# The first expanding MLP folded into the linear attention of a four-stage network

### Which function is being tuned?

```python
def _mlp(x, W, b, g, be):
    return jax.nn.gelu(_ln(x @ W + b, g, be), approximate=False)   # over the 64 of a head
q, k, v = heads(x @ Wq), heads(x @ Wk), heads(x @ Wv)              # 12 heads of 64
q, k = elu(q) + 1, elu(k) + 1
for i in range(3):                                                 # pool pairs of tokens
    kc = _mlp(kc.reshape(b, H, -1, 2, D).mean(axis=3), ...pool[i])
    vc = vc.reshape(b, H, -1, 2, D).mean(axis=3)
kc = kc / sqrt(kc.shape[2])                                        # 18 pooled tokens
kv = einsum('bhnd,bhne->bhde', kc, vc)
out = einsum('bhnd,bhde->bhne', q, kv)
out = out / (sum(q * kc.sum(2)) + 1e-06)
for i in reversed(range(3)):                                       # stages 5, 4, 3 in the kernel
    out = _mlp(out, ...exp[i])
out = out.transpose(0, 2, 1, 3).reshape(b, n, H * D) @ Wo + bo
```

### What does the change do?

The first expanding MLP (stage 5) moves from `dispatch` to `linear_attention`. Its weights are multiplied into the value weights, so that the state already holds values times the MLP's matrix, and a 65th column in each head holds the scaled denominator: the squares of 65 columns, summed, give the variance with the denominator's part of it, and the division by the denominator falls away. The tiles are reordered: 32 hold one sequence's text each, and every ninth holds the image tokens of eight sequences, whose products use a quarter of the array each. Queries are projected for two tiles at once (256 columns), keys for four (512). In `dispatch` two MLPs are left, (4, 3), and both take their inverse roots from GpSimd. Input and output transfers follow the new order.

```diff
-def linear_attention(m, xT, wq, ksum, aT):
+def linear_attention(m, xT, wq, big, aT):
+                def product(i, a):
+                    n, k = group_at[i]
+                    b = text_of(i)
+                    if a == 0:
+                        pe.wait_ge(q_ok, unit_at[n, 2] + 1)
+                        if b is not None:
+                            pe.wait_ge(kv_ok, 2 * b + 2)
+                        if i >= 2:
+                            pe.wait_ge(z_ok, i - 1)
+                    to = y[:, i % 2, a, 0:HALF]
+                    pe.matmul(to, m.ones3[:], m.tiny3[:].rearrange("p h e -> p (h e)"), start=True, stop=False)
+                    for h in range(3 * a, 3 * a + 3):
+                        cols = slice(h % 3 * QW, (h % 3 + 1) * QW)
+                        if b is not None:
+                            mm = pe.matmul(to[:, cols], q[:, slot_of[n], h, k * P:(k + 1) * P], kv_at(b)[:, h, :],
+                                           start=False, stop=(h % 3 == 2))
+                        else:
+                            for j in range(8):
+                                rows = slice(32 * (j // 2), 32 * (j // 2) + 32)
+                                mm = pe.matmul(to[rows, cols], qi[:, h, j // 2, j % 2, :], kv_at(8 * (i // GROUP) + j)[:, h, :],
+                                               start=False, stop=(h % 3 == 2 and j % 2 == 1), tile_position=(0, 32 * (j // 2)))
+                    mm.then_inc(u_mm, 1)
+
+                def turn(i, a):
+                    if a == 0:
+                        pe.wait_ge(z_ok, i + 1)
+                    if 2 * i + a >= 1:
+                        pe.wait_ge(g_ok, 2 * i + a)
+                    for k in range(3):
+                        mm = pe.transpose(tp[:, k * P:(k + 1) * P], z[:, i % 2, 3 * a + k, :], m.ident[:])
+                    mm.then_inc(tp_ok, 1)
...
+                for i in range(NT + 1):
+                    due = list(units.get(i + 1, [])) if i < NT else []
+                    b = text_of(i + 1) if i + 1 < NT else None
+                    for a in range(2):
+                        if i < NT:
+                            product(i, a)
+                    for a in range(2):
+                        if i >= 1:
+                            turn(i - 1, a)
+                        if b is not None:
+                            state(b, a)
+                        if due:
+                            project(*due.pop(0))
+                    while due:
+                        project(*due.pop(0))
 
             @block.scalar
...
+                for i in range(NT + 1):
+                    for a in range(2):
+                        if i < NT:
+                            square(i, a)
+                    for a in range(2):
+                        if i >= 1:
+                            gelu(i - 1, a)
+                    for n, u in units.get(i + 1, []) if i < NT else []:
+                        exp(n, u)
+                act.wait_ge(g_ok, 2 * NT)
 
             @block.vector
...
+                for i in range(NT):
+                    b = text_of(i + 1) if i + 1 < NT else None
+                    if b is not None:
+                        diagonal(b, 0)
+                    total(i)
+                    if b is not None:
+                        diagonal(b, 1)
+                    for n, u in units.get(i + 1, []):
+                        elu(n, u)
+                    scale(i)
...
-                    if n == nm - 1:
-                        dve.wait_ge(ss_ok, q + 1)
-                        inverse_root(rs[:, q % 4, :], ss[:, q % 4, :])
-                    else:
-                        dve.wait_ge(rs_ok, pow_at[q] + 1)
+                    dve.wait_ge(rs_ok, q + 1)
...
-                        if n < nm - 1 and inside(j - 2 * n):
+                        if inside(j - 2 * n):
                             rsqrt(n, j - 2 * n)
...
-                dispatch(m, "d0", lambda i, k: aT[:, i, k, :], (5, 4, 3), HP,
+                dispatch(m, "d0", lambda i, k: aT[:, i, k, :], (4, 3), HP,
```

More of the change, by code:

```diff
@@ L39 @@
 HP = NH // 2
+GROUP = 9
 A0 = NH * HD
@@ L153, in _ @@
                 sp.dma_start(tok_b[:], ins["tok_b"]).then_inc(loaded, 16)
[L155 to L169, removed]
+                for g in range(4):
+                    sp.dma_start(h[:, GROUP * g:GROUP * g + 8, :],
+                                 ins["txt"][8 * g:8 * g + 8].rearrange("b n d -> n b d")).then_inc(h_text, 16)
+                sp.wait_ge(h_text, 64)
             @block.tensor
@@ L244, in compute @@
         link(dve.tensor_tensor(rest[:], braw[:], bmean[:].unsqueeze(2).to_broadcast([3, 6, HD]), ALU.subtract))
+        link(dve.tensor_scalar(trest[:, 0:HD], rest[:, 5, :], 1e-6, None, ALU.mult))
+        link(dve.memset(trest[:, HD:], 1e-6 * DEN_SCALE))
+        for k in range(3):
+            link(dve.tensor_copy(tpart[:, k], trest[:]))
+            link(dve.tensor_tensor(trest[:], trest[:], tpart[:, k], ALU.subtract))
+        link(dve.tensor_scalar(tsel[:], tpart[:, 0], m.ident[0:3, 0:1], None, ALU.mult))
+        for k in (1, 2):
+            link(dve.scalar_tensor_tensor(out=tsel[:], in0=tpart[:, k], scalar=m.ident[0:3, k:k + 1],
+                                          in1=tsel[:], op0=ALU.mult, op1=ALU.add))
+        for h in range(HP):
+            dve.tensor_copy(m.tiny3[:, h, :], tsel[:]).then_inc(done, 1)
         for k in range(3):
@@ L352, in keys @@
     with ExitStack() as c:
-        ex = m.sb(c, "k_exp", [P, 2, HP, N])
-        kf = m.sb(c, "k_feat", [P, 2, HP, N])
-        ps = m.psum(c, "k_ps", [P, 2, 2, 512])
+        W = 4 * P
+        ex = m.sb(c, "k_exp", [P, 4, W])
+        kf = m.sb(c, "k_feat", [P, 4, W])
+        ps = m.psum(c, "k_ps", [P, 4, W])
         loaded, mm_ok, exp_ok, min_ok, k_ok, kp_ok = m.sems(c, "ky", "loaded mm_ok exp_ok min_ok k_ok kp_ok")
-        proj = lambda s: ps[:, s, :, 0:3 * N]
+        work = [(t, h) for t in range(NT // 4) for h in range(HP)]
         with m.nc.Block() as block:
@@ L377, in _ @@
                 pe.wait_ge(loaded, 16)
[L379 to L383, removed]
+                for n, (t, h) in enumerate(work):
+                    if n >= 4:
+                        pe.wait_ge(k_ok, n - 3)
+                    for k in range(2):
+                        mm = pe.matmul(ps[:, n % 4, :], wk[:, k, h * P:(h + 1) * P], xT[0:DC, 4 * t:4 * t + 4, k, :],
+                                       start=(k == 0), stop=(k == 1))
+                    mm.then_inc(mm_ok, 1)
@@ L385, in _ @@
             @block.scalar
             def _(act):
[L387 to L392, removed]
+                for n in range(len(work)):
+                    act.wait_ge(mm_ok, n + 1)
+                    if n >= 4:
+                        act.wait_ge(k_ok, n - 3)
+                    act.activation(ex[:, n % 4, :], ps[:, n % 4, :], ACT.Exp).then_inc(exp_ok, 1)
@@ L394, in _ @@
             @block.vector
             def _(dve):
[L396 to L402, removed]
+                for n, (t, h) in enumerate(work):
+                    s = n % 4
+                    dve.wait_ge(exp_ok, n + 1)
+                    dve.tensor_scalar(ex[:, s, :], ex[:, s, :], 1.0, None, ALU.min).then_inc(min_ok, 1)
+                    dve.wait_ge(min_ok, n + 1)
+                    dve.scalar_tensor_tensor(out=kf[:, s, :], in0=ps[:, s, :], scalar=0.0, in1=ex[:, s, :],
@@ L407, in elu @@
                                       ALU.add).then_inc(kp_ok, 1)
-                pipelined(dve, B, 2, (0, elu))
-                dve.wait_ge(kp_ok, B)
+                dve.wait_ge(kp_ok, len(work))
 def fill(m, sp, layer, first, last):
@@ new lines, with tile_of, text_of, kv_at @@
+QW = 2 * HD + 2
+HALF = HP // 2 * QW
+VROW = HP * QW
+def tile_of(b):
+    return GROUP * (b // 8) + b % 8
+def text_of(i):
+    return 8 * (i // GROUP) + i % GROUP if i % GROUP < 8 else None
+def linear_attention(m, xT, wq, big, aT):
+    tiles = list(range(NT))
+    groups = []
+    for i in tiles:
+        if i % GROUP < 8 and i % GROUP % 2:
+            groups[-1].append(i)
+        else:
+            groups.append([i])
+    group_at = {i: (n, k) for n, t in enumerate(groups) for k, i in enumerate(t)}
+    texts = [n for n, t in enumerate(groups) if len(t) == 2]
+    slot_of = {n: texts.index(n) % 2 for n in texts}
+    units = {0: []}
+    for i in tiles:
+        n, k = group_at[i]
+        if n + 1 < len(groups):
+            units[i + 1] = [(n + 1, u) for u in ((0, 1, 2) if len(groups[n]) == 1 else ((0, 1), (2,))[k])]
+        else:
+            units[i + 1] = []
+    unit_at = {}
+    for n, u in [(0, 0), (0, 1), (0, 2)] + [x for i in tiles for x in units[i + 1]]:
+        unit_at[n, u] = len(unit_at)
+    with ExitStack() as c:
+        ex = m.sb(c, "q_exp", [P, 2, 512])
+        q = m.sb(c, "q", [P, 2, HP, 2 * P])
+        qi = m.sb(c, "q_img", [P, HP, 4, 2, 32])
+        kv_in = m.sb(c, "kv_in", [NPOOL, 2, A0 + VROW])
+        sq = m.sb(c, "la_sq", [P, 2, NH, HD + 1])
```

(164 more changed lines are left out.)

316 lines of the change are left out of this document (116 added, 200 removed).

### What does the profiler show before the change?

The page is one execution under the profiler, slowest core; times in us unless marked ns, Lnnn a source line. Parts: engine busy times, 40 slices in busy tenths (PEclk is TensorE's granted clock), DMA queues, the critical chain, the costliest instruction groups (busy, mean ns, idle before and its releaser), DMA issues. The chain is left out here.

```text
span 3062.8 us, 54181 instructions
## 1 busy us (share of the span) xinstructions
PE 2541.7 (83%) x14441; PEld 2012.6 (66%) x14442; DVE 1745.5 (57%) x4741; ACT 1119.4 (37%) x2283; POOL 912.7 (30%) x1109
## 2 busy tenths in 40 slices
PE   4996699958887887619999999985787766999996
PEld 2975599946776666507767676752676555777773
DVE  6785366635566666635555555549898653333335
ACT  2264233314444444313333333331675122333332
POOL 0043111133335555552222222220234561222220
PEclk6996799978888888759999999995898558999995
DMA  4973200059411111131111111115001311111104
GB/s 139 307 207 106 74 14 13 13 165 307 141 29 40 40 40 50 49 115 46 48 46 46 46 46 48 47 50 166 7 1 39 125 55 38 37 37 36 37 30 143
DMA packets 203196, 231.70 MB, mean 76 GB/s; under 512 B 18589, under 2 KB 186303, under 8 KB 202331
## 3 DMA queue, kind: packets, MB, share of 16 engines
q1 hardware_dynamic: 180540, 184.73, 20.9%
q0 software_dynamic: 21888, 44.97, 4.3%
q10 hardware_dynamic: 640, 0.39, 0.1%
HBM read 86.24 MB, written 143.36 MB: 75 GB/s over the span
## 5 line engine op out<-in xcount | busy, mean ns | idle before, releaser
L1369 PE MATMUL x0hps<-big,x0xT 96*128 (+1 forms) x1280 | 475.6, 493 | 0.0
L1340 POOL DMA_INDIRECT expert_out<-x0y,x0at x160 | 155.5, 972 | 492.8 <-issue 274.2
L1369 PEld LDWEIGHTS x0hps<-big,x0xT 96*128 96x128 f32 (+1 forms) x1280 | 218.8, 191 | 94.0 <-issue 2.0
L908 PE MATMUL d0y<-mlp_w,big 128*128 128x128 f32 x1296 | 240.3, 331 | 0.0
L1228 POOL TENSOR_TENSOR d0rs<-d0ss,half 128x12 f32<-128x12 f32 x72 | 164.6, 2285 | 239.3 <-DVE d0ss L1056 238.0
L1369 PE MATMUL x1hps<-w,x1xT 97*128 (+1 forms) x640 | 234.7, 489 | 0.0
L1064 DVE TENSOR_TENSOR d0z<-d0y,d0rs 128x768 f32<-128x768 f32 x108 | 103.4, 957 | 220.3 <-POOL d0rs L1228 219.1
L908 PEld LDWEIGHTS d0y<-mlp_w,big 128*128 128x128 f32 x1296 | 193.1, 224 | 44.6 <-issue 44.6
L1443 DVE TENSOR_SCALAR region<-x0hps 128x384 f32<-128x384 f32 x160 | 89.2, 557 | 202.5 <-PE x0hps L1369 202.5
L993 ACT ACTIVATE d0sq<-d0y 128x384 f32<-128x384 f32 x216 | 106.2, 492 | 241.0 <-PE d0y L908 238.4
L1389 PEld LDWEIGHTS x0yps<-w,big 128*128 128x128 f32 x960 | 164.4, 189 | 44.2 <-issue 1.8
(11 more groups left out here) (405 smaller groups left out, 5423.5 us busy)
## 6 DMA issues: line engine op xcount, KB each, us to landing
slot_rows<-empty SPq DMA_DIRECT2D x111, 772.0 KB, 10.3
x0xin<-slot_rows SPq DMA_DIRECT2D x160, 96.5 KB, 1.9
w<-in_w SPq DMA_DIRECT2D x3, 4608.0 KB, 13.6
ga0g<-expert_out SPq DMA_DIRECT2D x36, 384.0 KB, 3.6
big<-in_w SPq DMA_DIRECT2D x16, 576.0 KB, 4.3
x1xin<-slot_rows SPq DMA_DIRECT2D x80, 96.5 KB, 1.9
ga1g<-expert_out SPq DMA_DIRECT2D x36, 192.0 KB, 3.0
h<-h_in SPq DMA_DIRECT2D x1, 3456.0 KB, 9.6
```

The source lines that it names most:

```text
L908: mm = pe.matmul(y[:, q % 2, a, k * P:(k + 1) * P], src(i, 3 * a + k), m.mlp_w[:, mlps[n], :], start=False, stop=(k == 2))
L1340: pool.indirect_dma_start(out=m.ys, out_offset=bass.IndirectOffsetOnAxis(ap=at[:, s:s + 1], axis=0), in_=y[:, s % 2, :], in_offset=None).t ...
L1369: mm = pe.matmul(hps[:, s, half, 0:HW], xT[0:r, s, k, :], w1[0:r, e, k, half * HW:(half + 1) * HW], start=(k == 0), stop=(k == 1))
```

### How long did it take before?

| | |
|---|---|
| median of 3 runs | 3063.2 us (3060.44 to 3063.49) |
| profiled execution's own time | 3064.61 us |
| span of the profile | 3062.8 us |
| PE (TensorE matmul) busy | 2541.7 us, 83% |
| DVE (VectorE) busy | 1745.5 us, 57% |
| ACT (ScalarE) busy | 1119.4 us, 37% |
| POOL (GpSimd) busy | 912.7 us, 30% |
| queries projected in the linear attention | from 354.1 to 633.3 us |
| first to last dense matmul of the expanding MLPs | 647.3 to 1264.8 us |

### What was expected?

The prediction took both touched stages to be paced by TensorE or nearly so. From 3063 us it took 115 for the dispatch, added 60 for the linear attention and took 8 for embedding and gather: 3000 us, range 2935 to 3060.

### Faster or slower?

New time over old: 1.0191, so slower.

The changed kernel takes 3123.8 us (3115.69 to 3124.3), against 3062.6 us before in the same rounds: a ratio of 1.0191, interval 1.0178 to 1.0203. Its clock is lower as a whole: 0.812 of full speed, mean granted over the profiled execution, against 0.863.

The account below looks back on a forecast made before the run.

Parts of the forecast that it names:

- The dispatch gains about 115 us: Dispatch: one MLP of three goes, 143 us of TensorE; about 115 us expected, as the MLPs left wait on GpSimd.
- Each of the two MLPs left waits 2.3 us for a power on GpSimd: Dispatch: each remaining MLP waits for a 2.3 us GpSimd power between a sum and a scale that VectorE runs in order.
- TensorE's work in the linear attention is 300 to 320 us, against 285: Linear attention: denominator work goes, transposes (37 us), bias matmuls (20 us) and image products come: 300 to 320 us, against 285.
- the state products, put at 51 us: Linear attention: the state products were to stay near 51 us of TensorE.
- the bias matmuls, put at 20 us without a row: Linear attention: bias matmuls that come in with the moved MLP, 20 us of TensorE.
- Two table loads a tile, between the projection and the next product: Linear attention: ScalarE alternates gelu and exp; if their tables differ, two loads of 1.28 us a tile.
- 9.5 to 10 us a tile, so the stage grows by about 60 us: Linear attention: a tighter loop takes 9.5 to 10 us a tile instead of 8.1, adding about 60 us.
- the unlikely case: Linear attention: chain not overlapped, tile 11.5 us or more, some 125 us added, clock falls, kernel about 3075 us; slower 0.09.
- Embedding and gather give 8 us, the rest is unchanged: Embedding without its copy and gather without its statistics give some 8 us; everything else unchanged.

### Why was the prediction wrong?

It said 3000 us, with a range of 2935 to 3060; measured were 3124 us, slower than before. The main cause is TensorE's clock in the linear attention. The change made TensorE stand still there ahead of one tile's products in two or so, waiting for an elu (52 us in 19 waits, 2.7 us in the mean), and the granted clock of the stage fell from 0.97 to 0.63. With those waits filled by matmuls whose results nobody reads, and nothing else changed, the stage went from 504.5 to 398.4 us, its clock to 0.88, and the kernel from 3124 to 3019 us.

- **The dispatch gains about 115 us: 143 us of TensorE's work, less something for waits on GpSimd.** It gained 148. The direction was right, both terms were mis-sized. TensorE's busy time from the first to the last scaled row fell by 117 us (478.4 to 361.8), not 143: the 143 are a third of groups whose times overlap (all matmul groups of that stage add up to 564 us, and TensorE was busy for 503), and the clock was a little lower (0.83 against 0.85). Its idle time did not grow but fell by 31 us (103.6 to 72.2), as the MLP that left took its waits along.
- **Each of the two MLPs left waits 2.3 us for a power on GpSimd.** That is true of one root alone (2.4 us, and 2.3 us for the eleven VectorE instructions), not of the loop: with the last MLP's roots put back on VectorE the kernel took 3095.6 us, 28 us less. The power has to wait behind row sends of 1.0 us on GpSimd; that this and the lower clock that went with it are the 28 us is read from the trace and was not tried by itself.
- **TensorE's work in the linear attention is 300 to 320 us, against 285.** Right in direction and too large: at nearly full clock (0.94, waits filled and loads left out) it was 292.6 us. Single terms were too small all the same: the state products, put at 51 us, took 61.9 us there, and the bias matmuls, put at 20 us without a row, 24.5 us.
- **Two table loads a tile, between the projection and the next product.** Right: 69 loads of 1.28 us in 36 tiles. With none (the exponential computed as a square) the stage took 68 us less. The Trainium skill, ScalarE: Activation LUTs, Table sets: the hidden batching unit, asks to batch activations by set; the trace agrees, since exponential and gelu in turn cost a load each time.
- **9.5 to 10 us a tile, so the stage grows by about 60 us.** This is the step that failed. The figure is near what a tile takes at 2.4 GHz: between 499.4 and 520.1 us, where the clock was mostly full, two tiles took 20.6 us. The mean was 504.5 / 36 = 14.0 us, because the same instructions ran at 1.2 GHz for most of the stage (six of the state in 1.67 us instead of 0.93). The stage grew by 212 us. Of these, 149 us are TensorE's busy time (434.5 against 285.1), of which about 8 us are more work, and so about 141 us the same work at the lower clock; 61 us are standing still (68.5 us against 7), and the ends of the stretches make up the rest. The clock had been put only into the unlikely case, a tile of 11.5 us, the stage 125 us longer and a chance of 9 in 100, though the dispatch of the kernel before already showed 0.85 at 82% busy. The outcome was worse than that case, and with waits ahead of about every second tile only.
- **Embedding and gather give 8 us, the rest is unchanged.** The net was 4 us, out of larger parts: 10.6 us gained up to the linear attention and about 9 us from layer 0's first expert matmul to layer 1's first transpose, which is more than twice the 8, and 16 us lost in the rest of layer 1, in pieces of up to 7 us (the largest in the last gather). Their causes were not tried.

That the clock is what made the stage so long is shown by the filled run: it has every matmul of the stage as it was, 57 us of others besides, and is 106 us shorter. That the waits bring the clock down is supported by every run: shortening them (no loads, 38 us instead of 52) gave 0.72, filling them 0.88, both together 0.94. It isn't proven free of a rival: the extra matmuls use the whole array, many of the stage's own do not, and whether they would help as much at a place without a wait was not tried. Nor are the waits the whole story, since from 747.5 to 775.7 us the changed kernel's TensorE was busy without a pause and its clock still stayed at 1.2 GHz. The loads matter beside it and with it: left out alone they gave 69 us, left out with the waits filled the kernel took 2965 us, 98 us less than before the change (without loads the exponential is not computed, so this is no kernel to use). What can be said for the folding is that with its loads kept and its waits filled the kernel took 3019 us, 44 us less than before. What undid it is the order of the loop, in which a projection and its elu stand directly ahead of the product that needs them. Moving the last projection of each pair one tile ahead took the wait ahead of the text products away (37.9 to 5.6 us), but others of about 1 us came up, TensorE stood still for 58 us instead of 68.5, the clock rose only to 0.70, and the kernel took 3069 us: it needs the loop without gaps, not one gap less.

The Trainium skill, TensorE: Matmul & The Clock Gate, What's actually happening, says that "the default state is throttled, and activity releases the throttle"; by that rule more matmuls can make a stage shorter, and the filled run agrees (504.5 to 398.4 us). The changed kernel does not agree everywhere: 28 us of unbroken work, from 747.5 to 775.7 us, left the clock at 1.2 GHz. The Trainium skill, TensorE: Matmul & The Clock Gate, A second HAM failure mode: psum-queue depth-cycling, tells of a kernel whose short stops between groups of matmuls swing the clock to and fro; here too the clock swings, between 0.50 and 0.84 in the means of 40 us stretches, with stops of 2.7 us in the mean.

### What carries over to other kernels?

When a change turns a stage in which TensorE hardly stops into one in which it stands still for 14% of the time, cost its matmuls at 1.2 GHz as well as at 2.4 GHz, and let the range hold both: here the difference was 141 us on 285. Before folding a stage with one ScalarE table into a loop with another, look what each engine does between the last matmul of one tile and the first of the next, and place there work whose inputs have long been ready. A few matmuls in the gap whose results nobody reads are a cheap test of whether the clock is the cost.

### What did the runs show of the hardware that was not expected?

- Adding 57 us of matmuls to a stage made it 106 us shorter, as the clock rose from 0.63 to 0.88.
- TensorE worked for 28 us without a pause (747.5 to 775.7 us of the changed kernel) and its clock stayed at 1.2 GHz all that time. Elsewhere it was back after less: the products at 510.3 us ran at 1.2 GHz, the state's at 514.2 us at 2.4 GHz. Why is open.
- The linear attention of the changed kernel, in which TensorE was busy 86% of the time (434.5 of 503 us), had a clock of 0.63; with its waits filled and its loads left out it was busy 94% (326.5 of 348) and had 0.94; the dispatch of the changed kernel, busy 83% (361.8 of 434), had 0.83. The busy share alone doesn't give the clock, also because the low clock makes the share larger. Why 0.63 in the one stage and 0.83 in the other is open.
- After a table load of 1.28 us the next activation started at once (load at 506.86, exponential at 508.15).
- GpSimd's power of 128x12 took 2.27 to 2.31 us in the changed kernel, as long as eleven VectorE instructions on the same 128x12 (2.26 us from the first to the scale).
